# A table built on the chip, first loads on other queues, four gate buffers and a new order of pieces in a six-layer network kernel

## The chip, the cores and the metric

The kernel runs on all 8 cores of one Trainium2 chip. Each core works alone on 2 of the 16 sequences (512 rows of 128). The time is the device time of the slowest core, in microseconds, as the median of 3 runs.

## The reference

```python
x = x + 0.5 * moe16(layernorm(x))      # 16 experts of width 88, top 2, softmax gates
x = x + mixer(layernorm(x))            # convolution of 4 taps, state-space scan, gated norm
x = x + 0.5 * moe16(layernorm(x))
x = x + 0.5 * moe8(layernorm(x))       # a shared expert and 8 of width 256, top 2, sigmoid
x = x + attention(layernorm(x))        # 16 heads of 8, rotary positions, linear bias, causal
x = x + 0.5 * moe8(layernorm(x))
# one expert of either kind: gate_e * (silu(x @ W1[e]) * (x @ W3[e])) @ W2[e]
```

The experts are computed densely: every row goes through every expert, and its gate is zero for those that were not chosen.

## The kernel before

The work is cut into twelve blocks, one for each layer and sequence (BOUNDS), and each expert block into steps of at most 256 hidden columns: a gate product and an up product on TensorE, an activation on ScalarE, products with the up half and the gate on VectorE, and the down product. Each operand of a large product is split into a high and a low float16 part, so a step has three passes. The high part of the hidden values is made on ScalarE and the low part on GpSimd. For the 16-expert blocks the gates, transposed to gT, are widened to the hidden columns by a product with a table of zeros and ones, sel (128x1408, bfloat16), which before is loaded whole. Every engine's program is a set of generators, each of which yields a number ahead of each piece; `interleave` emits the pieces in ascending order of that number, so the table AT fixes each engine's order of instructions, and semaphores keep the dependencies. TensorE also runs products with zeros or masks (idle_early, idle_mid, idle_late) whose results are not used.

Of the kernel before, what the change touches and what calls it, by code (L numbers as in the profile page):

```python
# [18 lines left out]
BF16 = mybir.dt.bfloat16  # L19
# [6 lines left out]
P = 128  # L26
# [34 lines left out]
HDEEP, HHDEEP = 3, 4  # L61
# [22 lines left out]
F1_FIRST = next(g for g, st in enumerate(STEPS) if st.kind == "F1")  # L84

# [16 lines left out]
def build(nc, io):  # L102
    ctx = ExitStack()
    with ctx:  # L104
# [26 lines left out]
        sel_loaded = sem("sel_loaded")  # L131
# [47 lines left out]
        sel = sb("sel", [P, TILES["F0"] * P], BF16)  # L179
# [10 lines left out]
        eact, eh = work_mem.take([P, 2, 512]), work_mem.take([P, HDEEP, 512])  # L190
# [79 lines left out]
        ROUTER, LATE_ROUTER = [("experts", experts), ("identb", identb)], [("wr1", wr["F1"]), ("rb", rb)]  # L270
# [71 lines left out]
        def pair_wait(eng, q, name, done):  # L342

            n = pair_use(q, name) // 2 + done
            if n:
# [3 lines left out]
        AT = {  # L349
            "whi": [5.2, 7.94, 14.33, 15.94, 18.49, 19.17],  # L350
            "wlo": [7.04, 8.82, 15.42, 17.78, 20.0, 24.76],
            "rhi": [8.48],
            "rlo": [8.74],
            "mixhi": [31.68],
            "mixlo": [34.38],
            "tap": [29.1, 32.08, 34.08, 36.18],
            "taphi": [31.32, 34.3, 36.29, 38.85],
            "taplo": [31.83, 35.98, 38.73, 41.74],
            "rate": [46.1],
            "latehi": [40.01, 43.39, 45.71, 50.96, 57.11, 58.9, 60.52, 65.34, 79.35],  # L360
            "latelo": [47.08, 56.07, 63.18, 69.13, 75.11, 76.8, 80.11, 86.16, 104.93],
            "weights_hi": [36.66],
            "weights_lo": [37.75],
            "stats": [4.9, 11.23, 33.38, 60.86, 67.33, 87.86, 98.05, 113.12, 132.44, 159.95, 177.18, 207.37],
            "rstd": [6.04, 12.36, 35.98, 62.51, 68.46, 88.99, 99.18, 114.57, 133.7, 161.09, 178.31, 208.51],
            "shift": [6.79, 13.18, 36.74, 63.27, 69.7, 89.75, 99.94, 115.33, 134.46, 162.09, 180.46, 209.26],
            "xn": [7.16, 13.55, 37.61, 63.64, 70.07, 90.12, 100.31, 115.87, 135.19, 163.6, 180.83, 209.64],
            "T": [8.6, 14.48, 40.16, 64.57, 71.0, 91.05, 101.24, 118.26, 136.26, 164.61, 181.9, 210.91],
            "xhi": [9.1, 15.18, 42.06, 65.07, 71.5, 91.55, 101.74, 118.76, 136.76, 165.3, 182.4, 211.41],
            "xlo": [9.53, 17.04, 42.84, 65.5, 72.6, 91.98, 102.58, 119.19, 137.19, 165.73, 182.83, 211.84],  # L370
            "logits": [10.0, 20.39, 73.06, 92.45, 103.37, 120.49, 189.13, 212.52],
            "top": [10.39, 22.57, 73.45, 92.84, 104.21, 121.35, 190.76, 213.32],
            "pow": [11.37, 28.11, 74.44, 93.82, 108.77, 124.94, 193.95, 216.51],
            "index": [12.23, 27.58, 74.44, 94.02, 106.56, 125.36, 195.89, 215.41],
            "weights": [13.42, 28.88, 76.61, 95.1, 110.19, 129.32, 197.81, 219.93],
            "parts": [16.42, 31.02, 78.76, 97.24],
            "gatesT": [17.87, 36.07, 80.2, 98.83],
# [9 lines left out]
            "act": [11.04, 15.45, 20.12, 21.88, 23.51, 26.04, 27.9, 39.52, 41.57, 44.86, 49.09, 54.0, 77.58, 81.21, 83.87, 88.05, 89.59,  # L387
# [11 lines left out]
            "hhi": [20.61, 21.35, 22.7, 26.31, 28.39, 29.0, 42.33, 42.86, 48.56, 54.27, 56.58, 58.58, 84.36, 86.12, 87.04, 91.82, 92.56,  # L399
# [3 lines left out]
            "hlo": [21.29, 22.41, 23.53, 26.99, 29.07, 30.19, 43.01, 48.68, 52.51, 54.95, 57.67, 59.05, 85.04, 89.66, 90.78, 92.5, 94.49,  # L403
# [3 lines left out]
            "down": [23.5, 24.16, 26.02, 28.44, 31.1, 31.76, 48.58, 56.88, 57.54, 58.2, 58.86, 59.55, 91.67, 93.37, 94.03, 94.69, 95.35,  # L407
# [3 lines left out]
            "fsum": [32.92, 60.39, 97.1, 112.65],  # L411
            "v": {10: 51.02, 11: 54.89, 42: 185.84, 43: 189.41, 44: 191.81, 45: 194.67, 46: 199.66},
            "gate": {24: 114.73, 25: 116.65, 26: 118.57, 27: 120.82, 28: 122.89, 29: 124.83, 30: 126.92, 31: 128.79, 32: 131.78,
# [1437 lines left out]
```

## Time and profile before

| | |
|---|---|
| time, median of 3 | 243.31 us (243.21 to 243.33) |
| profiled execution: its span on the slowest core | 242.9 us |
| spans of the 8 cores in it | 238.2 to 242.9 us |
| TensorE busy | 226.7 us (93%) |
| VectorE busy | 181.4 us (75%) |
| ScalarE busy | 148.1 us (61%) |
| GpSimd busy | 135.8 us (56%) |
| moved by DMA | 12.28 MB |

The span is from the first to the last instruction of one core, the time that of the whole execution. A busy engine may be working at a lower granted clock, so busy time alone does not say that it does its work at full speed.

### The profile page before, as it was taken

To read this page: it belongs to the slowest core of one execution; us is meant where nothing else is said; L and a number is where in the kernel's file an instruction comes from. 1 tells how busy PE (TensorE), PEld (TensorE's weight loads), DVE (VectorE), ACT (ScalarE), POOL (GpSimd) and SP (SyncE) were. 2 spreads that over 40 slices of the span, in tenths; PEclk is the share of its full clock that TensorE was granted. 3 is DMA by queue.
4 is the path that set the end of the run, shared out by engine and by line. 5 is a ranking of instruction groups with operands and counts; after the bars stand their busy time and mean duration, and the time that the engine had idled before them with its cause. 6 is when DMAs were issued, how large, how long until landed. Compare 5 with 4: busy or idle time off the path is not lost. (4 is left out here: it accounts for less than half of the span.)

```text
span 242.9 us, 6530 instructions; the slowest of 8 cores (238.2 to 242.9 us)
## 1 busy us (share of the span) xinstructions
PE 226.7 (93%) x2483; PEld 174.4 (72%) x2483; DVE 181.4 (75%) x538; ACT 148.1 (61%) x256; POOL 135.8 (56%) x148
## 2 busy tenths in 40 slices
PE   6688999999999889999999999998889999899994
PEld 2255976888586658789898897663765677789993
DVE  1488876787678888887777787987548975887775
ACT  3366437999777856374755643668511699756561
POOL 2143652597669668479656541534601099964851
PEclk9999999999999999999999999997958999999998
DMA  6997897000000004000000000000000000000000
GB/s 129 262 352 232 204 318 250 0 4 0 4 0 0 3 0 177 0 3 1 3 1 3 0 3 3 0 4 0 3 3 0 3 0 4 3 4 0 24 0 24
DMA packets 7038, 12.28 MB, mean 51 GB/s; under 512 B 2272, under 2 KB 5088, under 8 KB 6496
## 3 DMA queue, kind: packets, MB, share of 16 engines
q1 hardware_dynamic: 6144, 10.48, 13.9%
q10 hardware_dynamic: 864, 1.40, 2.4%
q8 instruction: 20, 0.33, 0.6%
q14 instruction: 10, 0.08, 0.1%
HBM read 11.61 MB, written 0.26 MB: 49 GB/s over the span
## 5 line engine op out<-in xcount | busy, mean ns | idle before, releaser
L697 POOL TENSOR_TENSOR work_mem<-work_mem 128x512 f16<-128x512 f32 (+1 forms) x59 | 66.8, 1143 | 44.5 <-ACT work_mem L856 44.5
L847 ACT ACTIVATE work_mem<-set 128x512 f32<-128x512 f32 (+1 forms) x60 | 34.5, 577 | 27.3 <-PE set L1448 24.8
L856 ACT ACTIVATE work_mem<-work_mem 128x512 f16<-128x512 f32 (+1 forms) x60 | 36.4, 614 | 15.3 <-DVE work_mem L1127 10.9
L1127 DVE TENSOR_TENSOR work_mem<-work_mem,set 128x512 f32<-128x512 f32 (+1 forms) x53 | 35.4, 669 | 9.8 <-ACT work_mem L847 4.6
L762 POOL TENSOR_TENSOR seq_mem<-work_mem,seq_mem 128x1024 f16<-128x1024 f32 x9 | 19.1, 2135 | 13.6 <-ACT seq_mem L937 13.1
L1504 PE MATMUL bO<-w2F1hi,work_mem 128*128 128x128 f16 x248 | 24.0, 219 | 0.1
L665 POOL TENSOR_TENSOR rstd<-vpe,neghalf 128x2 f32<-128x2 f32 x12 | 8.5, 707 | 22.5 <-DVE vpe L1015 22.4
L1146 DVE TENSOR_TENSOR work_mem<-work_mem,set 128x512 f32<-128x512 f32 (+1 forms) x24 | 15.4, 641 | 4.7 <-PE set L1483 3.5
L1188 DVE SCALAR_TENSOR_TENSOR x<-bO,rgate,x 128x128 f32<-128x128 f32 x56 | 16.9, 344 | 2.4 <-PE bO L1504 2.1
L1504 PEld LDWEIGHTS bO<-w2F1hi,work_mem 128*128 128x128 f16 x248 | 17.1, 98 | 1.1 <-DVE x L1188 0.3
L824 ACT ACTIVATE xn<-x,shift,rstd 128x128 f32<-128x128 f32 x24 | 10.5, 485 | 11.3 <-DVE shift L1029 11.3
L1504 PE MATMUL bO<-w2F0hi,work_mem 128*128 128x128 f16 x176 | 15.8, 219 | 0.0
L1322 DVE TENSOR_REDUCE stage_mem<-set 128x8 f32<-128x1024 f32 x12 | 14.5, 1220 | 0.5 <-PE set L1635 0.5
L1448 PE MATMUL set<-xhi,w1gF1hi 128*128 128x256 f16 x72 | 13.8, 274 | 0.1
L1448 PE MATMUL set<-xhi,w1uF1hi 128*128 128x256 f16 x72 | 13.8, 274 | 0.0
L1448 PE MATMUL set<-xlo,w1gF1hi 128*128 128x256 f16 x72 | 13.7, 273 | 0.0
L1448 PE MATMUL set<-xhi,w1uF1lo 128*128 128x256 f16 x72 | 13.7, 273 | 0.0
L1448 PE MATMUL set<-xlo,w1uF1hi 128*128 128x256 f16 x72 | 13.7, 273 | 0.0
L1448 PE MATMUL set<-xhi,w1gF1lo 128*128 128x256 f16 x72 | 13.7, 273 | 0.0
L935 ACT ACTIVATE work_mem<-set 128x1024 f32<-128x1024 f32 x10 | 10.3, 1029 | 4.8 <-PE bT L1740 2.9
L1376 PE MATMUL set<-gT 128*128 128x512 bf16 x39 | 11.1, 436 | 2.3 <-POOL va L646 2.3
L1504 PEld LDWEIGHTS bO<-w2F0hi,work_mem 128*128 128x128 f16 x176 | 11.8, 98 | 0.8 <-issue 0.2
(276 smaller groups left out, 596.4 us busy)
## 6 DMA issues: line engine op xcount, KB each, us to landing
conv_mem<-convw_dram SPq DMA_DIRECT2D x1, 2304.0 KB, 14.9
stage_mem<-w1g_dram SPq DMA_DIRECT2D x1, 1152.0 KB, 7.6
stage_mem<-w1u_dram SPq DMA_DIRECT2D x1, 1152.0 KB, 12.3
stage_mem<-w_dram SPq DMA_DIRECT2D x1, 1152.0 KB, 14.6
conv_mem<-spreadm_dram SPq DMA_DIRECT2D x1, 512.0 KB, 4.2
stage_mem<-w1g_dram SPq DMA_DIRECT2D x1, 448.0 KB, 11.3
stage_mem<-w_dram ACTq DMA_DIRECT2D x1, 448.0 KB, 11.9
stage_mem<-w1u_dram SPq DMA_DIRECT2D x1, 448.0 KB, 12.4
```

The costliest lines, as they stand in the source:

```text
L697: pool.tensor_tensor(ehh[1][:, g % HHDEEP, 0:w], eh[:, g % HDEEP, 0:w], ehh[0][:, g % HHDEEP, 0:w], ALU.subtract)\
L762: pool.tensor_tensor(plo[:, n % PRING, :], pt[:, n % PTRING, :], phi[:, n % PRING, :], ALU.subtract).then_inc(S["plo_pool"], 1)
L824: ins = act.activation(xn[:, t, :], x[:, t, :], ACT.Identity, scale=rstd[:, t:t + 1], bias=shift[:, t:t + 1])
L847: act.activation(eact[:, g % 2, 0:st.width], gate_of(g)[:, 0:st.width], func, scale=scale).then_inc(S["e_act_ready"], 1)
L856: act.activation(ehh[0][:, g % HHDEEP, 0:w], eh[:, g % HDEEP, 0:w], ACT.Copy).then_inc(S["e_hhi_ready"], 1)
L1127: return dve.tensor_tensor(dst, act_of(g), up, ALU.mult)
L1146: dve.tensor_tensor(dst, act_of(g), spread_gates[:, 0:st.width], ALU.mult).then_inc(S["e_h_ready"], 1)
L1188: ins = dve.scalar_tensor_tensor(row, down_of(g, t), rgate[:, st.stage, t, e:e + 1], row, ALU.mult, ALU.add)
L1322: dve.tensor_reduce(dst, pair_of(q, name)[:, :].rearrange("p (h k) -> p h k", k=P), AX, ALU.max, negate=True)\
L1376: nc.tensor.matmul(idle_bank[:, :], gT[:, 0:P], gT[:, :], start=True, stop=True)
L1448: ins = nc.tensor.matmul(dst[:, half * SEQ:(half + 1) * SEQ], W[name, st.kind][p][:, t * P:(t + 1) * P], xs[r][:, tok], start=n == 0 and h ...
L1504: ins = nc.tensor.matmul(down_of(g, t), ehh[p][:, g % HHDEEP, half * SEQ + t * P:half * SEQ + (t + 1) * P], W["w2", st.kind][r][:, tile * ...
```

## The change

The widening table is made by GpSimd from a table of 128x16 that is loaded in its place. The identity and the router's weights go to the head of ScalarE's queue, ahead of the first weights; the second sequence follows the first on SyncE's queue, and the chunks of first weights change places between the queues. The activated gate gets four buffers, in memory of its own, where it had two. The table AT and the places of the unused products are replaced whole; the numbers of unused products stay as they were.

```diff
-HDEEP, HHDEEP = 3, 4
+ADEEP, HDEEP, HHDEEP = 4, 3, 4
+IDLE = {"early": [4, 3, 6, 10], "mid": [12, 4, 3, 1], "late": [2, 2, 3, 3, 5, 4, 3, 4, 2]}
...
-        sel = sb("sel", [P, TILES["F0"] * P], BF16)
+        sel, selp = sb("sel", [P, TILES["F0"] * P], BF16), sb("selp", [P, E0], BF16)
-        eact, eh = work_mem.take([P, 2, 512]), work_mem.take([P, HDEEP, 512])
+        eact, eh = sb("eact", [P, ADEEP, 512]), work_mem.take([P, HDEEP, 512])
-        ROUTER, LATE_ROUTER = [("experts", experts), ("identb", identb)], [("wr1", wr["F1"]), ("rb", rb)]
+        ROUTER, LATE_ROUTER = [("selp", selp), ("experts", experts), ("identb", identb)], [("wr1", wr["F1"]), ("rb", rb)]
...
         AT = {      # a few of its lines
-            "tap": [29.1, 32.08, 34.08, 36.18],
+            "tap": [19.49, 22.27, 34.00, 36.37],
-            "T": [8.6, 14.48, 40.16, 64.57, 71.0, 91.05, 101.24, 118.26, 136.26, 164.61, 181.9, 210.91],
+            "T": [4.79, 15.84, 35.95, 59.10, 64.83, 85.98, 96.11, 111.03, 130.51, 158.39, 176.32, 204.27],
-            "logits": [10.0, 20.39, 73.06, 92.45, 103.37, 120.49, 189.13, 212.52],
+            "logits": [8.40, 17.84, 66.79, 86.93, 101.42, 115.70, 183.10, 207.39],
-            "values": [157.6, 166.2],
+            "values": [141.72, 165.05],
-        IDLE_MID = [(59.553, 12), (62.643, 4), (67.433, 3), (71.758, 1)]
-        IDLE_EARLY = [(8.603, 4), (10.148, 3), (12.348, 6), (14.483, 10)]
-        IDLE_LATE = [(152.998, 2), (157.608, 2), (159.538, 3), (161.638, 3), (164.618, 5), (175.353, 4), (177.698, 3), (179.448, 4),
-                     (181.908, 2)]
+    "idle_early": [8.75, 10.92, 11.57, 12.87],
+    "idle_mid": [56.34, 58.98, 64.29, 66.71],
+    "idle_late": [151.19, 155.57, 156.00, 156.65, 157.30, 162.83, 170.11, 173.38, 176.74],
...
         def _(sp):
             sp.dma_start(x[:, 0:ST, :], x_dram[:, 0]).then_inc(x_loaded[0], 16)
-            load(sp, "wr0", wr["F0"], wr0_loaded)
-            load(sp, "ident", ident, ident_loaded)
             sp.dma_start(x[:, ST:2 * ST, :], x_dram[:, 1]).then_inc(x_loaded[1], 16)
+            load_first(sp, "w1u", 0)
             load_first(sp, "w1g", 1)
-            load_first(sp, "w1u", 1)
             load_first(sp, "w2", 0)
+            load_first(sp, "w2", 1)
...
+            def gates_widened():
+                yield AT["sel"][0]
+                pool.wait_ge(router_loaded, ALL_ROUTER)
+                pool.tensor_copy(sel[:, :].rearrange("p (e i) -> p e i", i=I0), selp[:, :].unsqueeze(2).broadcast_to([P, E0, I0])).then_inc(sel_ready, 1)
...
         def _(act):
+            load(act, "ident", ident, ident_loaded)
+            load(act, "wr0", wr["F0"], wr0_loaded)
             load_first(act, "w1g", 0)
-            load_first(act, "w1u", 0)
-            load(act, "sel0", sel, sel_loaded)
             for n, dst in ROUTER:
                 load(act, n, dst, router_loaded)
-            load_first(act, "w2", 1)
+            load_first(act, "w1u", 1)
...
             def gates_act():
...
-                    if g >= 2:
-                        act.wait_ge(S["e_h_ready"], g - 1)
+                    if g >= ADEEP:
+                        act.wait_ge(S["e_h_ready"], g - ADEEP + 1)
...
                         if g == 0:
-                            pe.wait_ge(sel_loaded, 16)
+                            pe.wait_ge(sel_ready, 1)
```

## Rows read from the trace of the kernel before

**Rows 1.** Timelines of ScalarE, then TensorE: start us, us, engine, line, operation, idle before.

```profile
7.10 0.88 ACT L824 ACTIVATE xn<-x,shift,rstd 128x128 f32<-128x128 f32 x2 [1.46 <-DVE shift L1029]
...
9.89 0.44 PE L1411 MATMUL bT<-ident,xn 128*128 128x128 f32 x2 [2.16 <-DMA ident<-ident_dram]
...
15.61 0.38 PE L1448 MATMUL set<-xhi,w1uF0hi 128*128 128x256 f16 x2
...
20.78 0.38 PE L1483 MATMUL set<-gT,sel 128*128 128x256 bf16 x2
```

**Rows 2.** Stretches: length, busy PE, PEld, DVE, ACT, POOL (instructions), clock, DMA share, GB/s.

```profile
0.00:10.00 10.00, 5.59 (x17) 2.04 (x18) 2.60 (x10) 3.51 (x7) 2.37 (x20) 1.00 0.71 175
...
80.00:100.00 20.00, 17.62 (x185) 14.10 (x184) 16.81 (x57) 11.72 (x21) 14.07 (x20) 1.00 0.15 54
...
160.00:175.00 15.00, 13.86 (x225) 8.95 (x222) 10.78 (x23) 9.35 (x14) 9.13 (x5) 0.89 0.01 3
175.00:190.00 15.00, 13.65 (x129) 8.70 (x125) 9.95 (x22) 4.21 (x8) 0.70 (x1) 0.77 0.01 1
```

More of the change, by code:

```diff
@@ L84 @@
 F1_FIRST = next(g for g, st in enumerate(STEPS) if st.kind == "F1")
+IDLE = {"early": [4, 3, 6, 10], "mid": [12, 4, 3, 1], "late": [2, 2, 3, 3, 5, 4, 3, 4, 2]}
+AT = {
+    "sel": [6.28],
+    "whi": [5.43, 6.84, 11.62, 12.46, 13.29, 13.81],
+    "wlo": [6.08, 8.24, 13.56, 15.42, 19.29, 26.64],
+    "rhi": [5.33],
+    "rlo": [5.57],
+    "mixhi": [35.86],
+    "mixlo": [37.01],
+    "tap": [19.49, 22.27, 34.00, 36.37],
+    "taphi": [31.21, 31.60, 38.10, 38.96],
+    "taplo": [31.74, 33.64, 38.63, 38.64],
+    "rate": [34.45],
+    "latehi": [43.33, 47.03, 54.55, 56.02, 57.49, 61.04, 82.34, 87.26, 90.92],
+    "latelo": [45.09, 48.68, 65.14, 70.80, 72.39, 75.66, 84.88, 94.78, 96.38],
+    "weights_hi": [29.58],
+    "weights_lo": [52.63],
+    "stats": [0.70, 9.81, 32.66, 57.16, 62.98, 83.08, 92.98, 107.98, 127.47, 155.77, 171.90, 201.69],
+    "rstd": [0.24, 10.96, 33.80, 58.30, 64.49, 84.22, 94.13, 109.13, 128.61, 156.91, 173.05, 202.87],
+    "shift": [5.71, 14.56, 34.73, 59.03, 65.22, 84.96, 94.86, 109.92, 129.43, 157.88, 175.15, 203.84],
+    "xn": [6.07, 14.92, 35.09, 59.40, 65.58, 85.32, 95.26, 110.28, 129.79, 158.24, 175.51, 204.20],
+    "T": [4.79, 15.84, 35.95, 59.10, 64.83, 85.98, 96.11, 111.03, 130.51, 158.39, 176.32, 204.27],
+    "xhi": [7.49, 16.38, 37.29, 60.75, 66.96, 86.71, 100.31, 112.08, 131.13, 159.93, 177.22, 205.60],
+    "xlo": [7.91, 17.62, 38.02, 61.17, 68.27, 87.22, 100.92, 113.50, 131.55, 160.47, 177.63, 206.02],
+    "logits": [8.40, 17.84, 66.79, 86.93, 101.42, 115.70, 183.10, 207.39],
+    "top": [8.93, 19.89, 69.10, 88.05, 102.27, 117.14, 185.34, 208.36],
+    "pow": [9.97, 20.94, 70.14, 89.09, 103.53, 118.00, 187.51, 209.22],
+    "index": [10.79, 21.40, 69.97, 88.93, 104.21, 122.22, 188.44, 209.23],
+    "weights": [11.52, 23.34, 72.11, 89.99, 104.92, 124.19, 190.17, 212.52],
+    "parts": [13.72, 25.55, 72.40, 90.87],
+    "gatesT": [16.12, 27.95, 75.63, 93.18],
[9 rows of a table added]
+    "act": [8.80, 11.12, 15.88, 17.76, 17.77, 23.47, 23.48, 29.60, 32.01, 35.87, 43.34, 49.89, 72.74, 76.56, 76.57, 80.32, 82.35, 86.72, 87.29,
[11 rows of a table added]
+    "hhi": [19.94, 21.52, 23.46, 26.75, 26.76, 29.59, 35.88, 37.30, 42.46, 49.90, 52.60, 52.61, 80.31, 80.33, 82.36, 85.33, 87.27, 87.28, 95.28,
+        95.29, 100.32, 100.33, 100.36, 100.37, 100.38, 100.40, 110.29, 112.09, 112.10, 112.13, 112.14, 112.16, 112.18, 112.21, 112.24, 131.14,
+        131.15, 131.16, 135.83, 146.42, 147.24, 147.25, 181.14, 185.05, 187.50, 194.57, 194.58, 194.59, 200.04, 205.61, 205.65, 205.66, 205.68,
+        205.69, 205.74, 205.75, 205.76, 205.77, 205.80, 205.81],
+    "hlo": [21.59, 22.71, 24.17, 27.46, 29.76, 30.90, 37.47, 38.58, 50.85, 51.97, 53.80, 55.59, 81.50, 82.61, 86.48, 87.59, 89.75, 90.86, 97.98,
+        99.09, 101.31, 102.42, 104.91, 106.02, 106.65, 109.78, 111.76, 113.07, 114.18, 116.50, 118.97, 120.31, 122.50, 125.53, 129.26, 132.12,
+        133.24, 134.35, 138.02, 147.41, 148.52, 149.63, 184.32, 188.48, 189.59, 198.42, 199.53, 200.64, 201.75, 206.59, 210.19, 211.30, 212.41,
+        213.52, 217.49, 218.60, 219.72, 221.00, 223.06, 224.12],
+    "down": [25.44, 26.73, 27.96, 29.49, 30.82, 31.49, 39.13, 53.31, 53.99, 54.66, 55.33, 56.00, 82.09, 86.92, 89.28, 89.95, 90.63, 91.30, 98.24,
+        100.06, 103.50, 104.17, 106.16, 106.83, 107.83, 109.81, 113.16, 115.10, 116.58, 117.98, 120.17, 122.15, 125.03, 127.17, 129.27, 134.21,
+        135.97, 140.13, 142.81, 147.98, 151.20, 153.74, 186.25, 190.69, 193.19, 199.63, 200.96, 202.94, 205.14, 210.15, 213.44, 214.76, 216.75,
+        218.73, 218.74, 221.38, 221.39, 221.81, 223.68, 224.37],
+    "fsum": [32.21, 56.71, 92.03, 107.53],
+    "v": {10: 47.75, 11: 51.34, 42: 180.24, 43: 183.97, 44: 186.70, 45: 189.57, 46: 193.33},
+    "gate": {24: 109.59, 25: 109.95, 26: 113.52, 27: 113.54, 28: 117.97, 29: 117.99, 30: 118.01, 31: 122.89, 32: 124.21, 33: 127.49, 34: 131.57,
+        35: 135.09, 36: 136.89, 37: 140.34, 38: 143.77, 39: 149.09, 40: 152.56, 41: 152.57, 42: 186.72, 43: 190.19, 44: 193.35, 45: 198.52,
+        46: 201.70, 47: 203.85, 48: 206.03, 49: 209.91, 50: 212.55, 51: 212.56, 52: 212.59, 53: 212.60, 54: 212.61, 55: 212.64, 56: 212.65,
+        57: 224.13, 58: 224.14, 59: 224.15},
+    "mbias": [53.81, 58.31],
+    "mdt": [38.17, 60.86],
+    "dts": [40.18, 62.38],
+    "mpow": [40.69, 62.89],
+    "mexp": [42.37, 65.24],
+    "dts2": [42.58, 65.46],
+    "mbc": [39.14, 61.72],
+    "bcc": [42.45, 63.48],
+    "bcv": [42.93, 63.97],
+    "mxc": [42.63, 63.28],
+    "xcb": [45.57, 66.10],
+    "xv": [46.30, 66.83],
+    "mcum": [43.64, 66.52],
+    "ed": [48.51, 68.66],
+    "mg": [46.35, 66.61],
+    "gm": [48.34, 68.61],
+    "goff": [48.80, 69.06],
+    "trid": [43.09, 44.09, 65.15, 65.16],
+    "seg": [47.32, 47.89, 68.82, 68.91],
+    "decay": [49.02, 49.88, 69.97, 70.83],
+    "mt": [48.37, 48.38, 70.65, 70.66],
+    "mu2": [50.01, 70.63],
+    "gelu": [52.59, 72.73],
+    "myd": [51.01, 71.45],
+    "xsd": [48.69, 65.17],
+    "myoff": [51.00, 70.64],
+    "hm": [52.64, 72.12],
+    "hstats": [55.45, 76.20],
+    "hrstd": [56.87, 77.62],
+    "hn": [58.14, 78.86],
+    "hnT": [57.32, 79.05],
+    "hnTc": [60.16, 80.30],
+    "my": [60.33, 80.33],
+    "madd": [61.18, 78.90],
+    "bias": [134.36, 160.15],
+    "project": [131.59, 160.49],
+    "values": [141.72, 165.05],
+    "vcopy": [146.41, 166.47],
+    "vlo": [158.12, 168.68],
+    "rope": [133.75, 163.03],
+    "sum": [135.08, 164.37],
+    "qkhi": [135.81, 165.10],
+    "qklo": [136.87, 166.95],
+    "spread0": [135.53, 162.85],
+    "spread1": [137.30, 167.34],
+    "shi": [138.38, 168.15],
+    "slo": [139.25, 169.02],
+    "qcopy": [139.89, 170.59],
+    "kcopy": [140.32, 170.09],
+    "first": [140.14, 142.80, 145.72, 147.46, 147.88, 150.35, 170.77, 172.53, 174.24, 177.42, 177.74, 180.76],
+    "reduce": [142.63, 143.76, 146.19, 147.95, 149.08, 151.30, 172.88, 174.02, 176.15, 177.97, 179.10, 181.70],
+    "second": [148.66, 152.44, 154.36, 155.25, 158.38, 160.08, 178.13, 182.25, 184.80, 185.92, 188.97, 192.34],
+    "exp": [150.44, 153.38, 155.45, 156.39, 159.94, 159.95, 177.24, 181.16, 185.07, 187.52, 190.38, 192.72],
+    "exphi": [151.36, 156.75, 156.38, 159.01, 160.48, 162.67, 181.13, 184.12, 187.49, 190.36, 192.71, 194.55],
+    "plo": [152.46, 158.04, 158.52, 160.13, 160.14, 164.38, 173.06, 184.33, 189.60, 189.61, 189.62, 193.36],
+    "pv": [159.18, 160.18, 162.84, 163.80, 164.12, 165.19, 188.98, 190.42, 193.58, 193.90, 196.37, 197.32],
+    "negate": [143.78, 152.55, 175.16, 182.96],
+    "maxT": [146.03, 153.28, 175.29, 183.90],
+    "maxcopy": [147.23, 154.37, 176.72, 185.04],
+    "norm": [167.88, 198.50],
+    "heads": [169.89, 199.62],
+    "oTa": [170.31, 200.03],
+    "mixed": [170.76, 200.50],
+    "add": [170.10, 198.53],
+    "idle_early": [8.75, 10.92, 11.57, 12.87],
+    "idle_mid": [56.34, 58.98, 64.29, 66.71],
+    "idle_late": [151.19, 155.57, 156.00, 156.65, 157.30, 162.83, 170.11, 173.38, 176.74],
+    "pad": [83.72],
+}
@@ L130, in build @@
         ident_loaded, router_loaded, wr0_loaded = sem("ident_loaded"), sem("router_loaded"), sem("wr0_loaded")
-        sel_loaded = sem("sel_loaded")
+        sel_ready = sem("sel_ready")
         first_loaded = {(n, c): sem(f"{n}_loaded{c}") for n in ("w1g0", "w1u0", "w20") for c in range(2)}
@@ L346, in pair_wait @@
                 eng.wait_ge(pair_sem(q, name), n)
[L349 to L355, printed above, removed]
-            "tap": [29.1, 32.08, 34.08, 36.18],
[L357 to L367, printed above, removed]
-            "T": [8.6, 14.48, 40.16, 64.57, 71.0, 91.05, 101.24, 118.26, 136.26, 164.61, 181.9, 210.91],
-            "xhi": [9.1, 15.18, 42.06, 65.07, 71.5, 91.55, 101.74, 118.76, 136.76, 165.3, 182.4, 211.41],
-            "xlo": [9.53, 17.04, 42.84, 65.5, 72.6, 91.98, 102.58, 119.19, 137.19, 165.73, 182.83, 211.84],
-            "logits": [10.0, 20.39, 73.06, 92.45, 103.37, 120.49, 189.13, 212.52],
[L372 to L377, printed above, removed]
[9 rows of a table removed]
-            "act": [11.04, 15.45, 20.12, 21.88, 23.51, 26.04, 27.9, 39.52, 41.57, 44.86, 49.09, 54.0, 77.58, 81.21, 83.87, 88.05, 89.59,
[11 rows of a table removed]
-            "hhi": [20.61, 21.35, 22.7, 26.31, 28.39, 29.0, 42.33, 42.86, 48.56, 54.27, 56.58, 58.58, 84.36, 86.12, 87.04, 91.82, 92.56,
[3 rows of a table removed]
-            "hlo": [21.29, 22.41, 23.53, 26.99, 29.07, 30.19, 43.01, 48.68, 52.51, 54.95, 57.67, 59.05, 85.04, 89.66, 90.78, 92.5, 94.49,
[3 rows of a table removed]
-            "down": [23.5, 24.16, 26.02, 28.44, 31.1, 31.76, 48.58, 56.88, 57.54, 58.2, 58.86, 59.55, 91.67, 93.37, 94.03, 94.69, 95.35,
[3 rows of a table removed]
-            "fsum": [32.92, 60.39, 97.1, 112.65],
-            "v": {10: 51.02, 11: 54.89, 42: 185.84, 43: 189.41, 44: 191.81, 45: 194.67, 46: 199.66},
-            "gate": {24: 114.73, 25: 116.65, 26: 118.57, 27: 120.82, 28: 122.89, 29: 124.83, 30: 126.92, 31: 128.79, 32: 131.78,
[3 rows of a table removed]
-            "mbias": [39.62, 71.8],
-            "mdt": [43.62, 65.97],
-            "dts": [44.01, 66.36],
-            "mpow": [44.5, 66.84],
-            "mexp": [47.18, 68.54],
-            "dts2": [48.84, 70.07],
-            "mbc": [43.77, 66.12],
-            "bcc": [45.35, 67.65],
-            "bcv": [46.86, 68.33],
-            "mxc": [45.3, 67.43],
-            "xcb": [48.23, 70.41],
-            "xv": [49.18, 71.15],
-            "mcum": [49.9, 71.25],
-            "ed": [50.86, 71.86],
-            "mg": [50.4, 71.75],
-            "gm": [52.37, 72.94],
-            "goff": [52.84, 73.4],
-            "trid": [49.8, 50.87, 70.73, 72.48],
-            "seg": [51.44, 52.3, 73.21, 74.07],
-            "decay": [53.02, 53.51, 74.29, 75.15],
-            "mt": [53.67, 54.28, 75.39, 76.0],
-            "mu2": [53.93, 74.93],
-            "gelu": [54.81, 75.81],
-            "myd": [55.08, 76.74],
-            "xsd": [51.94, 73.55],
-            "myoff": [54.59, 76.25],
-            "hm": [57.11, 78.77],
-            "hstats": [58.97, 81.1],
-            "hrstd": [60.53, 82.66],
-            "hn": [61.86, 83.74],
-            "hnT": [62.64, 84.52],
-            "hnTc": [64.42, 85.64],
-            "my": [65.05, 86.27],
-            "madd": [66.86, 87.39],
-            "bias": [142.32, 204.55],
-            "project": [137.83, 167.56],
-            "values": [157.6, 166.2],
-            "vcopy": [158.52, 168.55],
-            "vlo": [162.34, 173.94],
-            "rope": [139.37, 169.1],
-            "sum": [140.71, 170.44],
-            "qkhi": [141.44, 171.18],
-            "qklo": [142.12, 172.19],
-            "spread0": [140.46, 171.61],
-            "spread1": [142.88, 172.93],
-            "shi": [143.32, 173.37],
-            "slo": [144.86, 174.47],
-            "qcopy": [145.52, 175.13],
-            "kcopy": [145.96, 175.57],
-            "first": [147.22, 148.08, 150.26, 152.66, 152.99, 156.08, 176.83, 177.69, 179.44, 182.72, 183.71, 186.09],
-            "reduce": [148.24, 149.38, 151.4, 153.15, 154.82, 157.07, 178.18, 179.32, 181.46, 183.18, 184.7, 187.19],
-            "second": [154.41, 158.67, 161.3, 161.63, 163.75, 166.64, 184.57, 187.61, 191.59, 192.58, 194.79, 196.97],
-            "exp": [155.4, 159.66, 161.76, 164.38, 166.49, 167.63, 185.56, 188.6, 192.18, 194.51, 196.35, 198.68],
-            "exphi": [157.6, 160.95, 162.68, 165.57, 167.56, 169.69, 186.48, 189.52, 193.1, 195.43, 197.76, 199.6],
-            "plo": [158.67, 162.22, 164.3, 166.64, 168.83, 171.05, 187.55, 190.75, 194.93, 197.01, 199.09, 201.17],
-            "pv": [162.89, 168.87, 169.48, 170.09, 171.0, 172.32, 193.57, 194.18, 197.83, 199.19, 201.8, 202.44],
-            "negate": [150.65, 158.34, 180.71, 188.46],
-            "maxT": [150.85, 159.53, 180.91, 189.28],
-            "maxcopy": [151.97, 160.65, 182.67, 190.44],
-            "norm": [173.14, 203.26],
-            "heads": [174.25, 204.4],
-            "oTa": [174.73, 204.88],
-            "mixed": [175.35, 205.45],
-            "add": [176.71, 206.42],
-        }
@@ L741, in pad @@
             def pad():
-                yield AT["madd"][1] + 1.0
+                yield AT["pad"][0]
                 ring_wait(pool, ("my", 1), 1)
@@ L764, in _ @@
             both = range(NSEQ)
-            interleave(row_powers(), route_powers(), gate_parts(), low_products(), late_low(), scaled_triangles(), mixer_rate(), *(mixer_biased(q) for q in both), *(step_powers(q) for q in both),
+            interleave(row_powers(), gates_widened(), route_powers(), gate_parts(), low_products(), late_low(), scaled_triangles(), mixer_rate(), *(mixer_biased(q) for q in both), *(step_powers(q) for q in both),
                        *(scaled_state(q) for q in both), *(mixer_powers(q) for q in both), pad(), *(biased(q) for q in both),
@@ L843, in gates_act @@
                     act.wait_ge(S["e_a_ready"], g + 1)
-                    if g >= 2:
-                        act.wait_ge(S["e_h_ready"], g - 1)
+                    if g >= ADEEP:
+                        act.wait_ge(S["e_h_ready"], g - ADEEP + 1)
                     func, scale = (ACT.Tanh, 0.5 / WSCALE) if g in BY_TANH else (ACT.Silu, 1.0 / WSCALE)
-                    act.activation(eact[:, g % 2, 0:st.width], gate_of(g)[:, 0:st.width], func, scale=scale).then_inc(S["e_act_ready"], 1)
+                    act.activation(eact[:, g % ADEEP, 0:st.width], gate_of(g)[:, 0:st.width], func, scale=scale).then_inc(S["e_act_ready"], 1)
             def high_products():
@@ L1108, in act_of @@
             def act_of(g):
-                return eact[:, g % 2, 0:STEPS[g].width]
+                return eact[:, g % ADEEP, 0:STEPS[g].width]
             def swished():
@@ L1381, in idle_early @@
             def idle_early():
-                for at, n in IDLE_EARLY:
-                    yield at
+                for i, n in enumerate(IDLE["early"]):
+                    yield AT["idle_early"][i]
                     zero_products(n)
             def idle_mid():
-                for at, n in IDLE_MID:
-                    yield at
+                for i, n in enumerate(IDLE["mid"]):
+                    yield AT["idle_mid"][i]
                     pe.wait_ge(attn_loaded, ALL_ATTN)
@@ L1395, in idle_late @@
             def idle_late():
-                for at, n in IDLE_LATE:
-                    yield at
+                for i, n in enumerate(IDLE["late"]):
+                    yield AT["idle_late"][i]
                     wait_gate_bank(pe, NSEQ * (PER_STAGE["F0"] * 2 + PER_STAGE["F1"]))
@@ L1836 @@
                                         (P, sum(EXPERT_TABLE.values())))
-    for name, e, i in (("sel0", E0, I0),):
-        s = np.tile(np.repeat(np.eye(e), i, axis=1), (3, 1))
-        arrays[name] = cat(s, np.zeros((P - 3 * e, e * i))).astype(bf)
+    arrays["selp"] = cat(np.tile(np.eye(E0), (3, 1)), np.zeros((P - 3 * E0, E0))).astype(bf)
     nc = _bacc.Bacc("TRN2", target_bir_lowering=False, num_devices=1)
```

52 rows, old and new, of the table AT are left out of this document.

## The prediction

> TensorE bounds this kernel: it is busy 226.7 of 242.9 us, 17.62 of 20 between 80 and 100 [rows 2]. The change removes none of its instructions; the unused products keep their counts too. So a gain can only come out of TensorE's idle time, 16.2 us, or out of stretches at a lower granted clock.
>
> At the start one wait is plain [rows 1]. The normalised rows of the first sequence are ready at 7.98 us (7.10 + 0.88), but their transpose starts at 9.89, released by the identity's load, which is third on SyncE's queue. With the identity first on ScalarE's queue this wait should go: 9.89 - 7.98 is 1.91, less 0.1 for the hand-over, 1.8 us. The first expert products follow the transpose and should move with it. Against that, the first up weights come later, but their product is only issued at 15.61, so there is room. The widened table is first read at 20.78, which leaves GpSimd time to make it.
>
> The rest is order. The first 10 us hold 4.4 us of idle time, so 11.8 us remain behind them: 2.4 us between 80 and 100, and 2.5 us between 160 and 190 [rows 2]. Four buffers for the activated gate let ScalarE run ahead, but none of these rows shows it short of a buffer, so I give them nothing. I put the gain of the new order at 1.2 us, an estimate: a tenth of the 11.8. Sum: 1.8 + 1.2 = 3.0, so 240.3 us.
>
> The strongest way to a slower kernel is the clock: in 160 to 175 TensorE got 0.89 and in 175 to 190 only 0.77 [rows 2]. If the new order spaces its products so that the first stretch also falls to 0.77, its 13.86 us of busy time grow by 13.86 x (0.89/0.77 - 1) = 2.2 us, and with the start's gain also lost in waits that the order adds, the time is 245.5 us.
>
> I predict 240.3 us, 8 times in 10 between 236.8 and 243.8. Faster by over 0.2%: 0.77; within 0.2%: 0.07; slower by over 0.2%: 0.16.

## The result and the profile after

The changed kernel takes 246.82 us (median of 4 runs, 246.17 to 247.46) against 243.32: a ratio of 1.0141, 95% interval 1.0119 to 1.0162. It is slower, where 240.3 was forecast. Some runs of the experiments fell in a slower state, in which some cores got a lower clock; all times and ratios below are of the other runs, and since an experiment's ratio leaves its profiled run out, it can differ from the quotient of the medians by up to 0.3%.

| | before | after |
|---|---|---|
| profiled execution: span of the slowest core | 242.9 us | 244.3 us |
| TensorE busy | 226.7 us | 224.7 us |
| VectorE busy | 181.4 us | 184.2 us |
| ScalarE busy | 148.1 us | 148.0 us |
| GpSimd busy | 135.8 us | 138.1 us |
| moved by DMA | 12.28 MB | 11.93 MB |

ScalarE's timeline after (start us, us, engine, line, operation, idle before). The first row here answers to the normalised rows of [rows 1]; `xn` comes once for each of the twelve blocks.

```profile
8.90 0.63 ACT L794 ACTIVATE w1gF0hi<-stage_mem 128x512 f16<-128x512 f32 x1 [1.95 <-DMA stage_mem<-w1g_dram]
9.44 0.86 ACT L833 ACTIVATE xn<-x,shift,rstd 128x128 f32<-128x128 f32 x2
...
16.64 0.94 ACT L794 ACTIVATE w1gF0hi<-stage_mem 128x896 f16<-128x896 f32 x1
22.02 0.95 ACT L794 ACTIVATE w1uF0hi<-stage_mem 128x896 f16<-128x896 f32 x1 [4.44 <-DMA stage_mem<-w1u_dram]
22.88 1.45 ACT L794 ACTIVATE w2F0hi<-stage_mem 128x512 f16<-128x512 f32 x2
24.24 0.86 ACT L833 ACTIVATE xn<-x,shift,rstd 128x128 f32<-128x128 f32 x2
```

ScalarE stands for 4.44 us in front of the second chunk of the up weights, and the rows of the second sequence come behind it, at 24.24 instead of 14.81. Their last operand is the shift that VectorE makes, which came at 14.44 before. So from 19.5 us on they could have been made:

```profile
19.14 0.33 DVE L1038 TENSOR_SCALAR shift<-mv,rstd 128x1 f32<-128x1 f32 x2
```

That the shift is 4.7 us later is not this load's doing: VectorE's new order has the routing of the gates and its half of the second gate chunk ahead of it. TensorE's timeline after answers to the other lines of [rows 1]:

```profile
10.44 0.41 PE L1420 MATMUL bT<-ident,xn 128*128 128x128 f32 x2 [3.19 <-ACT xn L833]
...
14.00 0.64 PE L1457 MATMUL set<-xhi,w1uF0hi 128*128 128x256 f16 x2
...
25.16 0.44 PE L1420 MATMUL set<-ident,xn 128*128 128x128 f32 x2 [4.29 <-ACT xn L833]
...
28.09 0.63 PE L1492 MATMUL set<-gT,sel 128*128 128x256 bf16 x2
28.52 0.60 PE L1457 MATMUL set<-xhi,w1uF0hi 128*128 128x256 f16 x2
```

The identity no longer makes TensorE wait, but the first transpose is 0.55 us later than before, since its rows are. The first product with the widened table is 7.3 us later. The stretches answer to [rows 2] (length, busy PE, PEld, DVE, ACT, POOL, clock, DMA share, GB/s):

```profile
0.00:10.00 10.00, 4.99 (x16) 1.82 (x16) 1.75 (x9) 2.69 (x6) 2.38 (x20) 1.00 0.65 159
10.00:20.00 10.00, 9.08 (x49) 4.90 (x50) 6.86 (x31) 3.24 (x6) 4.09 (x6) 0.83 0.99 335
20.00:33.00 13.00, 8.71 (x57) 6.24 (x56) 5.89 (x18) 6.58 (x12) 1.40 (x4) 0.87 0.47 135
...
80.00:100.00 20.00, 18.56 (x144) 13.52 (x142) 16.81 (x54) 13.94 (x24) 14.42 (x18) 1.00 0.08 25
...
160.00:175.00 15.00, 14.59 (x198) 8.86 (x195) 12.82 (x30) 12.69 (x19) 8.56 (x7) 1.00 0.01 2
175.00:190.00 15.00, 14.13 (x226) 10.25 (x225) 12.60 (x25) 5.41 (x8) 7.34 (x4) 1.00 0.01 2
```

The start has lost time and clock, and the attention blocks have won both. Between 10 and 33 us all eight cores had clock 1.00 before; after, only 3 of them had it from 10 to 20 us and only 2 from 20 to 33. The starts of `xn` show where, since all kernels make them in the same order; medians of the eight cores, in us:

| rows of | before | after |
|---|---|---|
| block 1 | 7.05 | 8.97 |
| block 2 | 14.10 | 22.79 |
| block 3 | 38.56 | 44.73 |
| block 10 | 164.89 | 171.50 |
| from block 10 to block 11 | 20.62 (18.52 to 22.16) | 16.86 (16.85 to 16.87) |

So 6.2 us are lost by block 3 and carried along, and 3.8 are won between blocks 10 and 11. The traces show about as many products there in both kernels: 258 to 261 on the cores before, 256 to 258 after. This is that stretch of the kernel before, then after, on the slowest core of each:

```profile
165.67:187.83 22.16, 20.83 (x258) 13.73 (x259) 14.02 (x24) 8.12 (x13) 6.40 (x4) 0.77 0.01 1
```

```profile
172.87:189.73 16.86, 15.93 (x258) 11.26 (x257) 14.55 (x26) 7.27 (x12) 9.47 (x5) 1.00 0.01 2
```

### The profile page after: what moved, and what is told of

Same layout as the page of the kernel before. It is cut to its first block, busy times and chain, and to the rows that moved or that the text cites. A ratio compares the mean times of both kernels' runs of the same rounds, so it can differ in the third digit from the quotient of the medians.

```text
span 244.3 us, 6529 instructions; the slowest of 8 cores (239.6 to 244.3 us)
## 1 busy us (share of the span) xinstructions
PE 224.7 (92%) x2483; PEld 173.4 (71%) x2483; DVE 184.2 (75%) x538; ACT 148.0 (61%) x256; POOL 138.1 (57%) x149
## 2 busy tenths in 40 slices
DMA packets 7038, 11.93 MB, mean 49 GB/s; under 512 B 2400, under 2 KB 5216, under 8 KB 6496
## 4 chain that ended last, share of the span: by engine, by line
PE 62%; DVE 14%; DMA 8%; issue 5%; ACT 5%; POOL 3%; DVEq 1%; ACTq 1%; POOLq 0%
PE set L1457 25%; PE bO L1513 11%; DMA stage_mem<-w1u_dram 8%; PE set L1552 2%; POOL seq_mem L771 2%; DVE x L1197 2%; PE bT L1749 2%; DVE stage_mem L1331 2%; PE set L1492 2%; PE set L1377 2%; PE set L1611 2%; PE set L1600 2%; PE set L1640 1%; PE set L1665 1%; PE set L1644 1%
## 5 line engine op out<-in xcount | busy, mean ns | idle before, releaser
L706 POOL TENSOR_TENSOR work_mem<-work_mem 128x512 f16<-128x512 f32 (+1 forms) x59 | 65.5, 1128 | 34.3 <-ACT work_mem L865 34.0
L856 ACT ACTIVATE eact<-set 128x512 f32<-128x512 f32 (+1 forms) x60 | 34.6, 579 | 32.0 <-PE set L1457 31.8
L865 ACT ACTIVATE work_mem<-work_mem 128x512 f16<-128x512 f32 (+1 forms) x60 | 35.7, 612 | 12.3 <-DVE work_mem L1136 5.2
L1136 DVE TENSOR_TENSOR work_mem<-eact,set 128x512 f32<-128x512 f32 x31 | 21.0, 685 | 7.5 <-PE set L1457 5.0
L771 POOL TENSOR_TENSOR seq_mem<-work_mem,seq_mem 128x1024 f16<-128x1024 f32 x9 | 20.0, 2243 | 10.6 <-ACT seq_mem L946 10.2
L1155 DVE TENSOR_TENSOR work_mem<-eact,set 128x512 f32<-128x512 f32 (+1 forms) x24 | 15.4, 640 | 5.0 <-PE set L1492 3.7
L1136 DVE TENSOR_TENSOR eact<-eact,set 128x512 f32<-128x512 f32 (+1 forms) x22 | 14.3, 648 | 4.8 <-PE set L1457 4.2
## 6 DMA issues: line engine op xcount, KB each, us to landing
stage_mem<-w_dram SPq DMA_DIRECT2D x1, 1152.0 KB, 15.3
stage_mem<-w1u_dram ACTq DMA_DIRECT2D x1, 448.0 KB, 18.4
```

What stands on the lines that cost most here:

```text
L706: pool.tensor_tensor(ehh[1][:, g % HHDEEP, 0:w], eh[:, g % HDEEP, 0:w], ehh[0][:, g % HHDEEP, 0:w], ALU.subtract)\
L771: pool.tensor_tensor(plo[:, n % PRING, :], pt[:, n % PTRING, :], phi[:, n % PRING, :], ALU.subtract).then_inc(S["plo_pool"], 1)
L856: act.activation(eact[:, g % ADEEP, 0:st.width], gate_of(g)[:, 0:st.width], func, scale=scale).then_inc(S["e_act_ready"], 1)
L865: act.activation(ehh[0][:, g % HHDEEP, 0:w], eh[:, g % HDEEP, 0:w], ACT.Copy).then_inc(S["e_hhi_ready"], 1)
L1136: return dve.tensor_tensor(dst, act_of(g), up, ALU.mult)
L1155: dve.tensor_tensor(dst, act_of(g), spread_gates[:, 0:st.width], ALU.mult).then_inc(S["e_h_ready"], 1)
```

## Why the load was late, as far as the trace shows it

These are the issues of the changed kernel (line, queue, KB, us from issue to landing):

```profile
conv_mem<-convw_dram SPq DMA_DIRECT2D x1, 2304.0 KB, 16.9
...
stage_mem<-w1u_dram ACTq DMA_DIRECT2D x1, 448.0 KB, 18.4
...
stage_mem<-w1g_dram ACTq DMA_DIRECT2D x1, 256.0 KB, 7.2
```

The up chunk was issued on ScalarE's queue at 3.65 us, last of seven, and landed at 22.0. The convolution's weights were issued on SyncE's queue at 3.69 and landed at 20.6, five times as large. The traffic by queue between 14 and 18 us (q1 is SyncE's, q10 ScalarE's: packets, MB, share of 16 engines):

```profile
q1 hardware_dynamic: 66, 1.22, 85.5%
q10 hardware_dynamic: 50, 0.15, 12.2%
```

The packets of SyncE's queue have 18 KB on average (1.22 MB / 66; a partition's row of the convolution's weights is 2304 / 128 = 18 KB), those of ScalarE's queue 3 KB (a row of the up chunk is 3.5 KB). So the counts lie much nearer to each other than the bytes, and the up chunk's queue moved an eighth of what the other moved. On the eight cores these 4 us show 60 to 95 packets against 30 to 70, and 0.99 to 1.35 MB against 0.07 to 0.24. Between 10 and 14 us the counts are 213 against 210 on this core, and 131 against 119 where they are furthest apart.

The page "DMA: Bandwidth & Descriptors" of the Trainium skill (section "Queues, rings and completion order") says that each DMA engine goes round the queues that have work, one packet at a time. With that the trace agrees between 10 and 14 us. Between 14 and 18 us it agrees only roughly: the counts are 66 against 50 on this core and 95 against 30 on the most uneven one.

## The experiments

**1. The up chunk on SyncE's queue.** Label e1_up_on_sync, 3 rounds.

```diff
             load_first(sp, "w1g", 1)
+            load_first(sp, "w1u", 1)
             load_first(sp, "w2", 0)
...
-            load_first(act, "w1u", 1)
```

> The changed kernel with one load moved: the second chunk of the first up weights (128x896, 448 KB) is issued on SyncE's queue right behind the gate chunk instead of last on ScalarE's queue. The table of pieces is untouched. Theory L (one late load at the head of an in-order engine): in the changed kernel this load takes 18.4 us and lands at 22.0, and ScalarE stands still from 17.6 to 22.0 in front of the rows of the second sequence. Here it lands before 15 us, ScalarE's rows of the second sequence start at 15 to 17 instead of 24.2, and the kernel takes 238.5 to 241.5 us, 5 to 8 below the changed kernel's 246.8. Rival O (the new order of pieces is itself slower, in the first stages as well as later): the load lands early but TensorE's waits only move, and the kernel stays above 244 us.

Measured: 241.64 us (241.43 to 242.16), ratio to before 0.9945 (0.9923 to 0.9966). The chunk takes 9.3 us and lands at 12.0. Rows of block 2 at 19.30, of block 3 at 39.63 (median of cores; 22.79 and 44.73 in the changed kernel). ScalarE's timeline of this kernel no longer shows a wait for it:

```profile
18.02 0.94 ACT L794 ACTIVATE w1gF0hi<-stage_mem 128x896 f16<-128x896 f32 x1
18.86 0.94 ACT L794 ACTIVATE w1uF0hi<-stage_mem 128x896 f16<-128x896 f32 x1
19.70 1.46 ACT L794 ACTIVATE w2F0hi<-stage_mem 128x512 f16<-128x512 f32 x2
21.06 0.87 ACT L833 ACTIVATE xn<-x,shift,rstd 128x128 f32<-128x128 f32 x2
```

One load is worth 5.2 us (246.82 - 241.64), and with it moved the change is a gain. The move also takes an issue of 1.67 us out of ScalarE's program, but ScalarE waits for the first gate chunk there in either kernel (until 9.06 and 8.90 us), so that is not where the time comes from. The median lies 0.1 us above the range that the theory gave. The rows of block 2 come 2 us later than it said in the median, and on the slowest core at 21.06, where VectorE's shift, which these rows need, comes at 20.01. So this load isn't the whole of what the start lost.

**2. The rows ahead of the late chunk.** Label e2_rows_first, 3 rounds. Numbers of two pieces in the table AT, so that ScalarE makes the rows of the second sequence, an activation and the copied gates before it turns to the chunk.

```diff
-    "whi": [5.43, 6.84, 11.62, 12.46, 13.29, 13.81],
-    "wlo": [6.08, 8.24, 13.56, 15.42, 19.29, 26.64],
+    "whi": [5.43, 6.84, 11.62, 17.72, 17.74, 17.75],
+    "wlo": [6.08, 8.24, 13.56, 17.635, 19.29, 26.64],
```

> The changed kernel with its loads untouched, so that the up chunk still lands at about 22 us. In ScalarE's order the rows of the second sequence, the third activation and the copied gates go ahead of the three pieces that wait for that chunk and those behind it, and VectorE's half of the chunk goes behind the rows' low part. Theory L in its strict form (the load's landing sets the end): the rows come at about 19.5 instead of 24.2, but the third up product can't start before the chunk is there and split, 22.0 + 0.95 + 1.1 = 24.1, against 28.5 in the changed kernel and 21.0 in the kernel before. So 3 to 4 us come back and the kernel takes 242.5 to 244 us. Rival O' (only the place of the rows in ScalarE's order matters): the whole of the loss comes back, 239 to 241 us. If ScalarE's order does not matter at all: 246 to 247 us.

Measured: 247.30 us, ratio 1.0177 (1.0157 to 1.0198). The rows of block 2 come at 19.98 instead of 22.79, those of block 3 at 44.19 instead of 44.73, and of the time nothing comes back. TensorE's timeline of the slowest core:

```profile
26.84 0.39 PE L1457 MATMUL set<-xhi,w1uF0hi 128*128 128x256 f16 x2 [2.27 <-DVE w1uF0lo L975]
...
29.21 0.63 PE L1457 MATMUL set<-xhi,w1uF0hi 128*128 128x256 f16 x2
...
30.49 2.46 PE L1552 MATMUL set<-conv_mem,win 128*128 128x384 f32 x6
```

The third up product still waits for the chunk, by way of VectorE's half of it, and starts at 26.84, 1.7 us ahead of the changed kernel's 28.52. Products behind it run at the lower clock (0.63 us a pair instead of 0.38), and the convolution's first product is at 30.49, only 0.6 us ahead of its 31.07. Both readings fall in their numbers: the order of the rows alone gives nothing, and the sum from the landing promised 3 to 4 us too much. It left out that the chunk's own pieces also move back in this order: ScalarE takes the chunk only at 23.95 us and VectorE its half at 25.70. So this run does not part the two delays, and it shows only that putting the rows first doesn't win the loss back.

**3. The convolution's weights later.** Label e3_conv_later, one run.

```diff
-            load(sp, "convw", convw, conv_loaded)
             load(sp, "win1", win1, conv_loaded)
             for n, dst in MIXER_LOADS:
                 load(sp, n, dst, mixer_loaded)
+            load(sp, "convw", convw, conv_loaded)
```

> The changed kernel with the up chunk still last on ScalarE's queue, but the convolution's weights (2304 KB), which SyncE issued within 0.05 us of it, are issued behind the small mixer loads. If the chunk is late because those 2304 KB share the DMA engines with it (theory S), it lands before 16 us and the kernel takes 239 to 243 us, as far as the convolution's weights, now later, do not make TensorE wait. If it is late because ScalarE's queue is slow by itself (theory Q), it lands at 20 to 22 us again and the time stays at 246 us or above.

Measured: 245.62 us. The up chunk, last on the same queue, issued at 4.67, takes 10.6 us and lands at 15.3 instead of 22.0. On the eight cores it takes 10.2 to 11.6 us, against 15.3 to 18.4 in the changed kernel. So the queue isn't slow by itself; the 2304 KB beside it made it so. But the weights themselves, issued at 12.90, now land at 28.8, and the gain is given back there, in TensorE's timeline:

```profile
28.86 3.78 PE L1552 MATMUL set<-conv_mem,win 128*128 128x384 f32 x6 [3.47 <-DMA conv_mem<-convw_dram]
```

**4. The order alone.** Label e4_order_alone, 3 rounds. The changed kernel with the queues, first loads and loaded table of the kernel before.

```diff
             sp.dma_start(x[:, 0:ST, :], x_dram[:, 0]).then_inc(x_loaded[0], 16)
+            load(sp, "wr0", wr["F0"], wr0_loaded)
+            load(sp, "ident", ident, ident_loaded)
             sp.dma_start(x[:, ST:2 * ST, :], x_dram[:, 1]).then_inc(x_loaded[1], 16)
-            load_first(sp, "w1u", 0)
             load_first(sp, "w1g", 1)
+            load_first(sp, "w1u", 1)
             load_first(sp, "w2", 0)
-            load_first(sp, "w2", 1)
...
-            load(act, "ident", ident, ident_loaded)
-            load(act, "wr0", wr["F0"], wr0_loaded)
             load_first(act, "w1g", 0)
+            load_first(act, "w1u", 0)
+            load(act, "sel0", sel, sel_loaded)
...
-            load_first(act, "w1u", 1)
+            load_first(act, "w2", 1)
```

> The changed kernel with the first loads, their queues and the loaded widening table of the kernel before: what is left of the change is the new order of pieces and the four gate buffers. Theory L+ (the order is a gain, the loads are the whole of the loss): the changed kernel wins about 5 us back between the rows of block 9 and block 10 (22.2 us apart before, 16.9 after), and only its start is behind. With the old loads the start is no later than before, give or take 1 us, and the kernel takes 238 to 241 us. Rival (the new order also loses at the start, since ScalarE and VectorE take pieces of weights ahead of rows): the second sequence's rows are still 3 us or more behind the 14.8 us of before, and the kernel takes 241.5 to 243.5 us.

Measured: 239.90 us (three runs, 238.60 to 240.36) against 243.04, ratio 0.9841 (0.9805 to 0.9877). Rows of block 2 at 17.42 (before 14.10), yet of block 3 at 38.35 (before 38.56). From block 10 to 11: 16.86 us on seven cores; on the eighth, where the clock fell, this stretch:

```profile
165.50:184.03 18.53, 17.59 (x258) 12.12 (x257) 14.56 (x26) 7.28 (x12) 9.48 (x5) 0.91 0.01 2
```

The rival saw rightly that block 2's rows are 3 us later; but TensorE has other work for most of that time, and the delay is gone by block 3. The time is in the range of the theory. Between 10 and 33 us the clock is 1.00 on all eight cores.

**5. The loads alone.** Label e5_loads_alone, 3 rounds: the kernel before with the other half, the new queues of experiment 4's diff turned round and the widening on GpSimd.

> The kernel before with the other half of the change alone: the first loads on their new queues and the widening table made by GpSimd; order of all other pieces and two gate buffers as before. Theory L: the second up chunk lands at about 22 us here too, the third up product can't start before 24.1 us where it started at 21.0, the first gate chunk lands 3 us later than before, and nothing later is won back: 246 to 250 us. Rival (the late load hurts only with the new order, which puts rows behind it): the old order hides it, 243 to 245 us.

Measured: 249.23 us, ratio 1.0276 (1.0227 to 1.0325). Rows of block 3 at 41.83, from block 10 to 11 20.84 us. The chunk lands at 21.8 (3.62 + 18.2), and the third up product starts at 24.67 on the slowest core, where it started at 21.00. ScalarE's timeline of this kernel:

```profile
21.86 0.95 ACT L790 ACTIVATE w1uF0hi<-stage_mem 128x896 f16<-128x896 f32 x1 [2.75 <-DMA stage_mem<-w1u_dram]
```

With the old order, too, ScalarE stands in front of it, and here the rows of block 2 had gone ahead. The rival falls: the old order does not hide the late load. The two halves multiply to 0.9841 x 1.0276 = 1.0113, close to the whole change's 1.0141.

**6. The widening later.** Label e6_widen_later, 3 rounds, on top of experiment 1.

```diff
-    "sel": [6.28],
+    "sel": [14.00],
```

> The changed kernel with the second up chunk on SyncE's queue (242.2 us with that alone) and, on top, the widening piece moved on GpSimd behind the first power of the gates, the second of the rows and the gates' parts; it waits for the 128x128 identity table of ScalarE's queue, which lands at 14 us, and before it those pieces stood behind that wait. If this wait is a part of the remaining delay of the second sequence's rows (5 to 6 us against the kernel before), the rows come 1 to 2 us earlier and the kernel takes 240.3 to 241.5 us. If the delay comes from ScalarE's order and the late first gate chunk, they stay at 20 to 21 us and the time at 242 us.

Measured: 241.42 us, ratio 0.9919 (0.9896 to 0.9943); experiment 1's interval overlaps it. Rows of block 2 at 19.28 against 19.30, of block 3 at 39.60 against 39.63. The widening at the head of GpSimd's order explains none of the remaining delay.

## Why the prediction was wrong

The main cause of the slower kernel is one load. The second chunk of the first up weights (448 KB) went to the end of ScalarE's queue and shared the DMA engines with the convolution's 2304 KB. It landed at 22.0 us instead of 15.6, and ScalarE, VectorE and TensorE, which take their pieces in a fixed order, stood in front of it. With this load alone put on SyncE's queue behind the gate chunk the kernel took 241.6 us instead of 246.8. A part of that is clock: from 20 to 33 us six of the eight cores of the changed kernel got only 0.74 or 0.87, and with the load moved all got 1.00. The other half, the order of the pieces with its four gate buffers, is a gain: with the old loads and the new order the kernel took 239.9 us, with the new loads and the old order 249.2, against 243.0 before.

- "A gain can only come out of idle time or of a lower clock": right. Both gains and losses are found there. From the normalised rows of the tenth of the twelve blocks (attention, second sequence) to those of the eleventh, the slowest core's trace has 258 products before and after, in 22.16 us at clock 0.77 and in 16.86 at 1.00.
- "The identity's wait goes, worth 1.8 us at the first transpose": missed. The wait for the identity went, but the transpose came at 10.44 us instead of 9.89. ScalarE first waits for the first gate chunk, now behind the identity and the router's weights on its queue, which lands at 8.9 us (1.71 + 7.2) instead of 4.5 (0.74 + 3.8), and the normalised rows stand behind that piece. The nearer load had been traded for the farther one, and I looked only at who was named in the old wait. That wait was also one core's: over the eight cores TensorE waited 0 to 2.16 us for the identity before, and on two of them not at all. The first expert product still came a little earlier, at 11.33 instead of 12.14, as the router's and the unused products now stand behind it.
- "The first up weights come later, but there is room": this is the step that failed. It holds for their first chunk, whose product moved from 15.61 to 14.00. It was never asked of the second chunk, whose product (the third up product of the first block) moved from 21.00 to 28.52. The diff shows its load going from SyncE's queue, ahead of the convolution's weights, to the end of ScalarE's, and the page before shows 2304 KB taking 14.9 us on the other queue; what was missing was to set the two beside each other.
- "GpSimd has time to make the table": its reader never waited for it. The widening piece made GpSimd wait 8.12 us for a load, and the gates' power behind it ran at 15.34 instead of 12.73. With the piece behind those powers, the up chunk already moved, the rows of blocks 2 and 3 did not move by more than 0.03 us; no cost of it was shown.
- "The new order wins 1.2 us, a tenth of the idle time behind the first 10 us": right in kind, too small. Alone it won 3.1 us by the medians (239.90 against 243.04) and 3.9 by the ratio (0.9841, 0.9805 to 0.9877, with only two runs of the new order in it). All of it lies between the rows of blocks 10 and 11, where 20.62 us became 16.86; the rows of block 10 themselves still came 0.3 us later. On the one core of the kernel before that kept clock 1.00 there, the stretch took 18.52. By that, as an estimate, about 1.7 us are the order itself and the rest, 2.1 in the median, is clock that no longer falls. The sum had no term for clock won back.
- The way to a slower kernel that I named, the clock in attention, did not happen; there it rose from 0.89 and 0.77 to 1.00. The clock fell at the start instead, on the slowest core to 0.83 between 10 and 20 us and 0.87 between 20 and 33, where TensorE had just stood idle for 3.19 us and was to do so for 4.29.

What stays open: with the up chunk moved the kernel is still 1.7 us above the one that has all the old loads (241.64 against 239.90; 2.5 us by the ratios). TensorE is busy without a gap between 20 and 33 us on all its cores, so the rest was lost earlier: the first transpose comes at 10.50 instead of 9.33 (medians of the cores), and between 10 and 20 us the clock is 0.83 on five cores and 0.66 on the slowest, where with the old loads it is 1.00 on all. The first gate chunk, 4.4 us later, is the nearest suspect for the transpose; no run moved it alone. Nor was it tried whether four gate buffers matter: they were in every kernel with the new order.

## What to carry to other kernels

When loads change queues, write down for each one when it lands and who stands behind its reader, the later chunks as much as the first: an engine that takes its pieces in a fixed order passes one late load on to everything. A load with short rows should not be left for last beside another queue's load with long ones; ahead of it on the same queue it took half the time (9.3 us against 18.4). And changes that come together are to be timed apart: here a gain of 1.6% was hidden under a loss of 2.8%.

## What the runs showed of the hardware

- Two queues did not share the DMA engines by bytes: between 14 and 18 us SyncE's queue moved 1.22 MB in 66 packets and ScalarE's 0.15 MB in 50. Over the eight cores the packets stood at 60 to 95 against 30 to 70, and 4 us earlier they were equal to within 12. With the large load moved out of the way the same 448 KB on the same queue took 10.6 us instead of 18.4.
- The granted clock between the rows of blocks 10 and 11 fell with the old order on seven cores of eight (0.77 to 0.92) with the old loads and on all eight (0.84 to 0.92) with the new ones. With the new order it fell on one core of eight (0.91) with the old loads and on none with the new ones. TensorE idles 22.16 - 20.83 = 1.33 us there in the old order and 0.93 in the new. Idle time alone does not settle it: the one core of the old order that kept 1.00 idled 18.52 - 17.20 = 1.32 us. The clock reads either of two levels, 1.2 and 2.4 GHz, so 0.77 means that about half the stretch ran at the lower one.
